# A decoder layer on one core: the mixer's stages in a new order, and its skip term on VectorE

## The chip, the cores and the metric

The kernel runs on one core of one Trainium2 chip. The metric is device time in microseconds (us) of one execution, lower is better. Times before the change: 2463.16, 2448.59 and 2448.85 us, median 2448.85 us.

The core's engines work through queues of their own, in order, and meet at semaphores: TensorE (PE: matmuls; PEld is its weight load), VectorE (DVE), ScalarE (ACT), GpSimd (POOL), and SyncE (SP), which here only issues DMAs.

## The reference, cut to what matters

A batch of 32 sequences of 256 tokens with 256 channels, all float32, goes through three layers: a selective-state mixer, a cross-attention over 77 context rows, and a mixture of eight experts. The change touches the mixer alone:

```
z, xc, Bm, Cm, dtm = split(x @ in_proj_w.T)     # 512, 512, 8, 64, 64 columns
dt  = softplus(Bm + dt_bias)
xh  = silu(causal_conv4(xc)).reshape(.., 8 heads, 64)
a   = exp(dt * A)                                # one decay for a token and a head
h_t = a_t * h_{t-1} + Cm_t (x) xh_t;   y_t = <h_t, dtm_t>     # scan over the tokens
y   = y + xh * D_param                           # the skip term
y   = y * silu(z)
y   = rms_norm(y, norm_w) @ out_proj_w.T
x1  = layernorm(x + y)
```

## The kernel before, in words

`mixer_phase` (lines 119 to 854) takes one sequence, called an item, after another. It does not scan: the decays of all pairs of tokens are made as exponentials of differences of running sums, and the mixer becomes matmuls. Every engine has a list of stages, and `run_steps` (line 80) walks it: in step s a stage of lag g works on item s - g. The order of the list is the order in the engine's queue, so a stage that waits holds up all that stand behind it in its engine. The first and last steps are written out, those between are a hardware loop of two items a turn. There is no planner; the order is written out by hand.

The stages, with the lines where their work stands in the profile:

- TensorE (list at 464): `in_x(0)`, `in_x(1)` (convolution input, into `ps_xc`), `in_bc`, `in_z` (B/C rows and gate), each a product of float32r parts in three matmuls (helper lines 114 to 116); `step_size` (356); `cumulate` (382, running sums); `scores` (391, 392); `decay(0..2)` (404, exponents into `ps_s`); `turn_x` (416, transposes); `mix` (434, 16 matmuls into `ps_y`, each as two instructions); `out(0)`, `out(1)` (output projection, into `p6`); `squares_sum` (461).
- ScalarE (list at 585): `conv_first` (487), `exp_decay(0..2)` (495), `y_high` (503), `softplus` (507, 511), `normalise` (518), `squares` (525), `take_bc` (532), `take_x` (539), `x_high` (545), `take_sums` (557), `silu_z` (564), `cum_high` (570), `silu_conv` (577). Both `silu` stages lie between two loads of a function table.
- VectorE (list at 773): `taps(0..2)` (617, the other three taps of the convolution, four channel blocks each), `bias_dt` (626, 632), `mask_g` (639), `weigh(0..2)` (648), `log_decay` (656, 661), `cum_parts` (672, 678, 681), `join` (690, 699), `residual` (709, 713, 717), `negate` (721).
- GpSimd (list at 852): `skip` (794), `y_low` (804), `inv_std` (838, 842), `add_squares` (811, 815), `x_low` (784), `inv_rms` (832), `spread_cum` (824).
- SyncE (list at 312): `store`, `load_x`, `load_xT_ahead`, and `blank_rows`, three DMAs an item of 780 KB each that fill a scratch tensor of a later layer.

The skip term: GpSimd's `skip` multiplies the convolved input `sx` by `D` into `xd` (two products of 128x512), VectorE's `join` adds `xd` to `ps_y` in place (two sums of 128x512, line 690) and multiplies by the gate into `y` (two more, line 699).

Some tiles exist once: `ps_xc`, `ps_y`, `ps_s` (`in_z`, `decay` and `turn_x` all write it), `p7` (`scores`, `cumulate` and `squares_sum`), `mt`, `to_t`, `to_s`. So one item's work waits for the one before it at several places. In `cum_parts` VectorE writes `cum`, then two products into `to_s`; as soon as `cum` is there GpSimd's `spread_cum` writes `to_t` from it.

Of the kernel before, what the change touches and what calls it, by code (L numbers as in the profile page):

```python
# [118 lines left out]
def mixer_phase(nc, n_seq, signals, following, routing, xT, x, x1, w_in, w_out, norm_w, conv_w, conv_b, A_log, D_cols, dt_bias, masks):  # L119
# [17 lines left out]
    with ExitStack() as ctx:  # L137
# [3 lines left out]
        def sem(name):  # L141
# [46 lines left out]
        to_s_sel = sb("to_s_sel", [ROWS, NT])  # L188
# [5 lines left out]
        xd = sb("xd", [P, MI, L])  # L194
# [52 lines left out]
        s_xlo, s_xd, s_lm, s_ylo, s_add, s_ri, s_ve, s_rs = (  # L247
            sem(n) for n in ("xlo", "xd", "lm", "ylo", "add", "ri", "ve", "rs"))
# [8 lines left out]
        def _(sp):  # L257
# [54 lines left out]
            run_steps(sp, n_seq, [(store, 4), (load_x, 1), (load_xT_ahead, 0), (load_following, 0), (blank_rows, 0)],  # L312
# [4 lines left out]
        def _(pe):  # L317
# [101 lines left out]
            def mix(b):  # L419

                pe.wait_ge(s_xt, b.count(1, 1))
                pe.wait_ge(s_mt, b.count(NB, NB))
                if b.known() and b.value() == n_seq - 1:
                    pe.wait_ge(s_y, b.ago(1).count(2, 2))
                else:
                    pe.wait_ge(s_bcc, b.ago(-1).count(1, 1))
                    pe.wait_ge(s_v, b.ago(-1).count(1, 1))
                    if not b.before(1):
                        pe.wait_ge(s_y, b.ago(1).count(2, 2))
                for m in range(MI):  # L430
                    for c in range(NT):
                        for a in range(2):
                            h = 2 * m + a
                            last = pe.matmul(ps_y[HD * a:HD * a + HD, m, P * c:L], x_t[:, c, HD * h:HD * h + HD],
                                             mt[:, h, 2 * P * c:2 * P + P * c], start=(c == 0), stop=(c == NT - 1))
                    if m % 2:
                        last.then_inc(s_Y, 1)
# [16 lines left out]
            def squares_sum(b):  # L454
# [10 lines left out]
                (in_x(0), 0), (scores, 1), (decay(0), 1), (in_x(1), 0), (decay(1), 1), (in_bc, 0), (step_size, 0),  # L465
                (decay(2), 1), (out(0), 2), (turn_x, 1), (out(1), 2), (squares_sum, 2), (in_z, 0), (cumulate, 0),
                (mix, 1)], spare=2)

        @block.scalar
        def _(act):  # L470
# [9 lines left out]
            def conv_first(b):  # L480

                if not b.before(1):
                    act.wait_ge(s_sx, b.ago(1).count(1, 1))
                for m in range(MI):
                    if m % 2 == 0:
                        act.wait_ge(s_xc, b.count(2, m // 2 + 1))
                    act.activation(conv[:, m, :], ps_xc[:, m, :], ACT.Identity,  # L487
                                   bias=cb[:, m:m + 1], scale=cw[:, m, D_CONV - 1:D_CONV]).then_inc(s_tap, 1)
# [58 lines left out]
            def x_high_next(b):  # L547
                if not (b.known() and b.value() + 1 >= n_seq):
                    x_high(b.ago(-1))
# [22 lines left out]
            def silu_conv(b):  # L572
                act.wait_ge(s_conv, b.count(12, 12))
                if not b.before(2):
                    act.wait_ge(s_T, b.ago(2).count(1, 1))
                    act.wait_ge(s_xd, b.ago(2).count(1, 1))
                act.activation(sx[:, b.par, :, :], conv[:, :, :], ACT.Silu).then_inc(s_sx, 1)
                act.preload_act_table_set(LOG_EXP_SET)

            def keys_high(b):  # L580
# [5 lines left out]
                (exp_decay(0), 1), (y_high, 2), (exp_decay(1), 1), (conv_first, 0), (exp_decay(2), 1), (softplus, 0),  # L586
                (normalise, 3), (squares, 2), (take_bc, 0), (take_x, 1), (x_high_next, 0), (take_sums, 2),
                (keys_high, 1), (silu_z, 0), (cum_high, 0), (silu_conv, 0)], spare=2)

        @block.vector  # L590
        def _(dve):
# [16 lines left out]
            def taps(i):  # L608
                def run(b):

                    for m in range(MI):
# [52 lines left out]
            def cum_parts(b):  # L664

                dve.wait_ge(s_chi, b.count(1, 1))
                if b.before(1):
                    dve.wait_ge(s_sel, 12)
# [7 lines left out]
                if not b.before(1):  # L676
# [3 lines left out]
                                  to_s_sel[32:64, :].unsqueeze(2).to_broadcast([32, NT, P]), ALU.mult)  # L680
# [3 lines left out]
            def join(b):  # L684

                dve.wait_ge(s_xd, b.count(1, 1))
                for half in range(2):
                    dve.wait_ge(s_Y, b.count(2, half + 1))
                    at = (slice(None), slice(2 * half, 2 * half + 2))
                    dve.tensor_tensor(ps_y[at], ps_y[at], xd[at], ALU.add).then_inc(s_t1, 1)  # L690
                dve.wait_ge(s_zs, b.count(1, 1))
                if not b.before(2):
                    dve.wait_ge(s_yhi, b.ago(2).count(1, 1))
                    dve.wait_ge(s_ylo, b.ago(2).count(1, 1))
                    dve.wait_ge(s_sq, b.ago(2).count(1, 1))
                for half in range(2):
                    dve.wait_ge(s_t1, b.count(2, half + 1))
                    at = slice(2 * half, 2 * half + 2)
# [30 lines left out]
            def prep_decay():  # L729
# [25 lines left out]
                dve.tensor_scalar(to_s_sel[:, :], of_block[:, :], sign[:, 0:1], -1.0, ALU.mult, ALU.mult  # L755
# [13 lines left out]
            def keys_low(b):  # L769
# [4 lines left out]
                (join, 2), (residual, 3), (mask_g, 1), (weigh(0), 1), (negate, 3), (weigh(1), 1), (taps(0), 0),  # L774
                (weigh(2), 1), (bias_dt, 0), (taps(1), 0), (log_decay, 0), (taps(2), 0), (cum_parts, 0), (prep_once, 0),
                (keys_low, 2)], spare=2)

        @block.gpsimd
        def _(pool):
# [6 lines left out]

            def skip(b):

                pool.wait_ge(s_sx, b.count(1, 1))
                if not b.before(1):  # L790
                    pool.wait_ge(s_t1, b.ago(1).count(2, 2))
                for half in range(2):
                    at = slice(2 * half, 2 * half + 2)
                    last = pool.tensor_tensor(xd[:, at, :], sx[:, b.par, at, :],
                                              dc[:, at].unsqueeze(2).to_broadcast([P, 2, L]), ALU.mult)
                last.then_inc(s_xd, 1)
# [51 lines left out]
            def x_low_next(b):  # L848
# [1587 lines left out]
```

## Time and profile before

| | us |
|---|---|
| median of the runs | 2448.85 |
| profiled execution | 2449.33 |
| span of its profile | 2447.3 |
| mean granted TensorE clock | 0.922 of 2.4 GHz |

| engine | busy us | share of the span |
|---|---|---|
| PE (PEld) | 2131.4 (1917.9) | 87% (78%) |
| DVE | 1668.8 | 68% |
| ACT | 1386.3 | 57% |
| POOL | 1092.1 | 45% |

The mixer fills about the first 892 us. Its first item reaches `cum_parts` at 22.19 us, its last at 856.43 us. A share of busy time is an average over three layers that have different limits; the rest of the span, from 892 us on, is code that the change does not touch.

### The profile page before, as it was taken

To read this page: it belongs to the slowest core of one execution; us is meant where nothing else is said; L and a number is where in the kernel's file an instruction comes from. 1 tells how busy PE (TensorE), PEld (TensorE's weight loads), DVE (VectorE), ACT (ScalarE), POOL (GpSimd) and SP (SyncE) were. 2 spreads that over 40 slices of the span, in tenths; PEclk is the share of its full clock that TensorE was granted. 3 is DMA by queue.
4 is the path that set the end of the run, shared out by engine and by line. 5 is a ranking of instruction groups with operands and counts; after the bars stand their busy time and mean duration, and the time that the engine had idled before them with its cause. 6 is when DMAs were issued, how large, how long until landed. Compare 5 with 4: busy or idle time off the path is not lost. (4 is left out here: it accounts for less than half of the span.)

```text
span 2447.3 us, 53349 instructions
## 1 busy us (share of the span) xinstructions
PE 2131.4 (87%) x15868; PEld 1917.9 (78%) x15869; DVE 1668.8 (68%) x4452; ACT 1386.3 (57%) x2937; POOL 1092.1 (45%) x1344
## 2 busy tenths in 40 slices
PE   6777777777776769899999999999996999999968
PEld 6766677667766768788888888888885999999944
DVE  7566556655666543366677677677675799999966
ACT  5555555555555553376666666666663555555525
POOL 2443434443444320114344344343343577777767
PEclk9888888888888789999999999999998999999965
DMA  7333323333333015422222222222221877777648
GB/s 270 116 109 139 117 104 107 134 123 104 104 130 130 22 70 203 163 66 83 89 72 73 77 69 77 77 69 75 72 72 63 270 253 259 258 259 260 225 151 288
DMA packets 178777, 330.47 MB, mean 135 GB/s; under 512 B 26300, under 2 KB 52932, under 8 KB 178692
## 3 DMA queue, kind: packets, MB, share of 16 engines
q1 hardware_dynamic: 165732, 293.75, 36.3%
q0 software_dynamic: 12960, 35.67, 3.9%
q8 instruction: 43, 0.70, 0.1%
q14 instruction: 42, 0.34, 0.0%
HBM read 176.20 MB, written 153.15 MB: 135 GB/s over the span
## 5 line engine op out<-in xcount | busy, mean ns | idle before, releaser
L1586 ACT ACTIVATE b_wk_f<-b_ps_s,b_nmx 128x77 f32<-128x77 f32 x1024 | 233.7, 347 | 16.6 <-DVE b_nmx L1632 16.6
L1594 ACT ACTIVATE b_pT<-b_ps_pT 77x1024 f32<-77x1024 f32 x128 | 130.7, 1021 | 142.3 <-PE b_ps_pT L1490 142.3
L2053 ACT ACTIVATE c_hid<-c_ps_h,c_b_c 128x256 f32<-128x256 f32 x284 | 111.3, 475 | 162.9 <-PE c_ps_h L116 162.8
L2183 POOL DMA_INDIRECT made_scratch<-c_o_s,c_to x142 | 160.0, 1127 | 91.2 <-issue 46.0
L672 DVE SCALAR_TENSOR_TENSOR a_cum<-a_p,a_of_part,a_cum_hi 64x256 fp32r<-64x256 f32 x32 | 15.2, 476 | 266.1 <-ACT a_cum_hi L570 266.1
L1857 POOL DMA_INDIRECT sent_scratch<-b_x_t,b_pos x128 | 128.1, 1001 | 141.7 <-DVE b_x_t L1728 101.9
L461 PE MATMUL a_p<-a_one_col,a_s_all 128*128 128x1 f32 x128 | 31.5, 350 | 174.1 <-POOL a_s_all L815 174.1
L1648 DVE TENSOR_TENSOR k_wk_lo<-b_ps_oT,k_wk_lo 128x512 fp32r<-128x512 f32 x128 | 88.0, 687 | 130.5 <-ACT k_wk_lo L1600 130.5
L461 PEld LDWEIGHTS a_p<-a_one_col,a_s_all 128*128 128x128 f32 x128 | 28.8, 313 | 180.3 <-POOL a_s_all L815 100.0
L1575 ACT ACTIVATE b_qT<-b_ps_q,b_bq_s 128x256 f32<-128x256 f32 x256 | 107.5, 471 | 105.6 <-PE b_ps_q L116 104.4
L114 PE MATMUL c_ps_o<-w,c_h_hi 128*128 x568 | 161.5, 284 | 4.7 <-DVE c_h_lo L2088 4.6
L115 PE MATMUL c_ps_o<-w,c_h_hi 128*128 x568 | 160.4, 282 | 0.0
L116 PE MATMUL c_ps_o<-w,c_h_lo 128*128 x568 | 160.3, 282 | 0.0
L1478 PE MATMUL b_ps_s<-b_kz,b_qT 128*128 128x154 f32 x1024 | 155.3, 293 | 5.3 <-ACT b_wk_f L1586 5.2
L617 DVE SCALAR_TENSOR_TENSOR a_conv<-a_ps_xc,a_cw,a_conv 128x254 f32<-128x254 f32 (+2 forms) x384 | 157.9, 472 | 0.6 <-ACT a_conv L487 0.6
L114 PE MATMUL b_ps_out<-b_wo_hi,k_wk_lo 128*128 128x256 f32 x512 | 158.2, 309 | 0.0
L1873 POOL CAST w<-k_c_f 128x256 f32 (+1 forms) x32 | 15.1, 473 | 317.5 <-DMA k_c_f<-in_c_w 317.5
L114 PE MATMUL b_ps_q<-k_wk_hi,b_wq_hi 128*128 128x256 f32 x512 | 153.7, 300 | 2.6 <-DVE k_wk_hi L1624 1.6
L495 ACT ACTIVATE a_e_x<-a_ps_s 128x1024 f32<-128x1024 f32 x96 | 99.1, 1032 | 91.5 <-PE a_ps_s L404 91.5
L824 POOL TENSOR_TENSOR a_to_t<-a_cum,a_to_t_sel 32x1024 fp32r<-32x1024 f32 x32 | 65.7, 2055 | 189.6 <-DVE a_cum L672 189.6
L115 PE MATMUL b_ps_out<-b_wo_lo,k_wk_lo 128*128 128x256 f32 x512 | 144.5, 282 | 0.0
L1478 PEld LDWEIGHTS b_ps_s<-b_kz,b_qT 128*128 128x128 f32 x1024 | 139.4, 188 | 6.0 <-issue 6.0
(311 smaller groups left out, 8234.0 us busy)
## 6 DMA issues: line engine op xcount, KB each, us to landing
sent_scratch<-r_none SPq DMA_DIRECT2D x90, 780.0 KB, 6.2
b_wq_hi<-parts_scratch SPq DMA_DIRECT2D x18, 1024.0 KB
b_wq_lo<-parts_scratch SPq DMA_DIRECT2D x18, 1024.0 KB, 5.1
k_wk_hi<-parts_scratch SPq DMA_DIRECT2D x18, 1024.0 KB
k_wk_lo<-parts_scratch SPq DMA_DIRECT2D x17, 1024.0 KB
d_got<-made_scratch SPq DMA_DIRECT2D x32, 512.0 KB, 4.9
keys_scratch<-k_k_s SPq DMA_DIRECT2D x8, 1232.0 KB, 4.7
b_kz<-keys_scratch SPq DMA_DIRECT2D x64, 154.0 KB, 2.8
```

The lines of the kernel that those rows point to most:

```text
L114: eng.matmul(out, lh, rh, start=start, stop=False)
L115: eng.matmul(out, lh, rl, start=False, stop=False)
L116: return eng.matmul(out, ll, rh, start=False, stop=stop)
L495: act.activation(e_x[:, j, :, :].rearrange("p h t -> p (h t)"), ps_s[:, :, :].rearrange("p b t -> p (b t)"), ACT.Exp).then_inc(s_exp, 1)
L617: dve.scalar_tensor_tensor(out=conv[:, m, by:L], in0=ps_xc[:, m, 0:L - by], scalar=cw[:, m, D_CONV - 1 - by:D_CONV - by], in1=conv[:, m, b ...
L1478: last = pe.matmul(s_scores[:, i, 2 * j:2 * j + 2, :], qT[:, u.par, i, P * j:P * j + P], kz[:, b.par, :, GM * g + i, :], start=True, stop= ...
L1575: last = act.activation(qT[:, u.par, i, :], ps_q[:, L * i:L * i + L], ACT.Identity, bias=bq_s[:, m:m + 1], scale=HD ** -0.5)
L1586: last = act.activation(pe_[:, u.par, c, :], s_scores[:, c // (C // GM), c % (C // GM), :], ACT.Exp, bias=nmx[:, u.par, c:c + 1])
L1594: act.activation(pT[:, u.par, :, :], ps_pT[0:LK, :, :], ACT.Copy).then_inc(s_pTc, 1)
L1857: pool.indirect_dma_start(routing.sent, bass.IndirectOffsetOnAxis(pos[:, b.par, 2 * c + n:2 * c + n + 1], 0), x2_t[:, b.par, c, :], None). ...
L2053: last = act.activation(hid[:, t.par, T * m:T * m + T], ps_h[t.par][:, m // 2, T * (m % 2):T * (m % 2) + T], ACT.Gelu, bias=b1_c[:, head.p ...
L2183: pool.indirect_dma_start(routing.made, bass.IndirectOffsetOnAxis(to[:, t.slot, c:c + 1], 0), o_s[:, t.par, c, :], None).then_inc(s_sent[t ...
```

## The change

1. All five lists have a new order and new lags. A stage's arithmetic is the same, except in the points below. `mix`, `conv_first` and `join` are split into halves, so that other stages stand between them; `residual` is split into `residual` and `moments` (lines 713 and 717).
2. `skip`, its tile `xd` and its semaphore are gone. `join(half)` has one `scalar_tensor_tensor` for each channel block (128x256): `ps_y = sx * D + ps_y`, four an item, in place of two sums of 128x512.
3. The second product into `to_s` (line 681) becomes a `tensor_tensor` against a broadcast column of `to_s_sel`, which gets a third column, in place of a `tensor_scalar`.
4. More steps are written out ahead of the loop (6 or 8 instead of 4), and none are kept back behind it beyond the last lags.

The diff, cut to its core:

```diff
-            run_steps(sp, n_seq, [(store, 4), (load_x, 1), (load_xT_ahead, 0), (load_following, 0), (blank_rows, 0)],
+            run_steps(sp, n_seq, [(store, 4), (load_xT_ahead, 0), (load_x, 2), (load_following, 0), (blank_rows, 0)],
                       spare=2)
...
-            def mix(b):
...
+            def mix(half):
+                def run(b):
+                    if half == 0:
+                        pe.wait_ge(s_xt, b.count(1, 1))
+                        pe.wait_ge(s_mt, b.count(NB, NB))
+                    if b.known() and b.value() == n_seq - 1:
+                        pe.wait_ge(s_y, b.ago(1).count(2, half + 1))
+                    elif half == 0:
+                        pe.wait_ge(s_bcc, b.ago(-1).count(1, 1))
+                    else:
+                        pe.wait_ge(s_v, b.ago(-1).count(1, 1))
+                    for m in (2 * half, 2 * half + 1):
...
             run_steps(pe, n_seq, [
-                (in_x(0), 0), (scores, 1), (decay(0), 1), (in_x(1), 0), (decay(1), 1), (in_bc, 0), (step_size, 0),
-                (decay(2), 1), (out(0), 2), (turn_x, 1), (out(1), 2), (squares_sum, 2), (in_z, 0), (cumulate, 0),
-                (mix, 1)], spare=2)
+                (in_bc, 1), (decay(2), 2), (in_x(1), 1), (out(0), 3), (turn_x, 2), (squares_sum, 3), (out(1), 3),
+                (cumulate, 1), (in_z, 1), (mix(0), 2), (scores, 1), (mix(1), 2), (decay(0), 1), (in_x(0), 0),
+                (decay(1), 1), (step_size, 0)], peel=6)
...
             run_steps(act, n_seq, [
-                (exp_decay(0), 1), (y_high, 2), (exp_decay(1), 1), (conv_first, 0), (exp_decay(2), 1), (softplus, 0),
-                (normalise, 3), (squares, 2), (take_bc, 0), (take_x, 1), (x_high_next, 0), (take_sums, 2),
-                (keys_high, 1), (silu_z, 0), (cum_high, 0), (silu_conv, 0)], spare=2)
+                (conv_first(1), 2), (take_x, 3), (take_sums, 4), (take_bc, 2), (cum_high, 2), (normalise, 5), (silu_z, 2),
+                (x_high_later, 0), (silu_conv, 2), (exp_decay(0), 2), (y_high, 3), (exp_decay(1), 2), (squares, 3),
+                (softplus, 1), (exp_decay(2), 2), (conv_first(0), 1), (keys_high, 2)], peel=8)
...
-                dve.tensor_scalar(to_s[32:64, 1, :], cum[32:64, P:2 * P].bitcast(F32), to_s_sel[32:64, 0:1], -1.0,
-                                  ALU.mult, ALU.mult).then_inc(s_to_s, 1)
...
+                dve.tensor_tensor(to_s[32:64, 1, :], cum[32:64, P:2 * P].bitcast(F32),
+                                  to_s_sel[32:64, NT:NT + 1].to_broadcast([32, P]), ALU.mult).then_inc(s_to_s, 1)
...
-                dve.wait_ge(s_xd, b.count(1, 1))
-                for half in range(2):
...
-                    dve.tensor_tensor(ps_y[at], ps_y[at], xd[at], ALU.add).then_inc(s_t1, 1)
...
+            def join(half):
+                def run(b):
+                    at = slice(2 * half, 2 * half + 2)
+                    if half == 0:
+                        dve.wait_ge(s_sx, b.count(1, 1))
                     dve.wait_ge(s_Y, b.count(2, half + 1))
+                    for m in (2 * half, 2 * half + 1):
+                        dve.scalar_tensor_tensor(out=ps_y[:, m, :], in0=sx[:, b.par, m, :], scalar=dc[:, m:m + 1],
+                                                 in1=ps_y[:, m, :], op0=ALU.mult, op1=ALU.add).then_inc(s_t1, 1)
...
+                    dve.wait_ge(s_t1, b.count(MI, 2 * half + 2))
                     dve.tensor_tensor(y[:, b.par, at], ps_y[:, at], zs[:, b.par, at], ALU.mult).then_inc(s_y, 1)
+                return run
...
             run_steps(dve, n_seq, [
-                (join, 2), (residual, 3), (mask_g, 1), (weigh(0), 1), (negate, 3), (weigh(1), 1), (taps(0), 0),
-                (weigh(2), 1), (bias_dt, 0), (taps(1), 0), (log_decay, 0), (taps(2), 0), (cum_parts, 0), (prep_once, 0),
-                (keys_low, 2)], spare=2)
+                (residual, 3), (weigh(0), 1), (bias_dt, 0), (moments, 3), (weigh(1), 1), (negate, 3), (weigh(2), 1),
+                (log_decay, 0), (taps(0, 0, 1, 2, 3), 0), (taps(1, 0, 1, 2, 3), 0), (cum_parts, 0),
+                (taps(2, 0, 1, 2, 3), 0), (join(0), 1), (mask_g, 0), (join(1), 1), (prep_once, 0), (keys_low, 1)], peel=6)
...
-            def skip(b):
...
             run_steps(pool, n_seq, [
-                (skip, 1), (y_low, 2), (inv_std, 3), (add_squares, 2), (x_low_next, 0), (inv_rms, 2), (spread_cum, 0)],
-                spare=2)
+                (spread_cum, 1), (x_low_later, 0), (y_low, 2), (inv_std, 3), (add_squares, 2), (inv_rms, 2)],
+                peel=6)
```

## Rows read from the trace of the kernel before

**Rows 1.** The page's slices, granted TensorE clock in tenths, forty slices

```profile
PEclk9888888888888789999999999999998999999965
```

**Rows 2.** Windows: stretch, us, busy us (count) per engine, clock, DMA share, GB/s

```profile
14.00:44.50 30.50, 23.06 (x142) 20.80 (x143) 23.15 (x50) 17.52 (x30) 6.67 (x5) 0.83 0.69 247
44.50:65.30 20.80, 17.86 (x146) 16.06 (x144) 15.49 (x27) 14.31 (x22) 10.62 (x9) 1.00 0.93 335
65.30:856.40 791.10, 596.20 (x4120) 542.50 (x4118) 473.12 (x1015) 442.55 (x667) 329.50 (x318) 0.87 0.32 110
856.40:892.00 35.60, 20.44 (x130) 17.17 (x126) 19.54 (x40) 15.81 (x19) 17.14 (x19) 0.77 0.07 23
```

**Rows 3.** Waits, 65.3 to 856.4 us: who waited for whom, us, times, longest

```profile
DVE a_cum L672 <- ACT a_cum_hi L570: 250.9, 29, 8.9
...
PE a_p L461 <- POOL a_s_all L815: 171.9, 29, 6.0
ACT a_v_ex L507 <- DVE a_v_na L632: 125.6, 29, 4.4
```

**Rows 4.** Timeline of VectorE, one step: start, us, what, [idle before]

```profile
447.26 0.48 DVE L672 SCALAR_TENSOR_TENSOR a_cum<-a_p,a_of_part,a_cum_hi 64x256 fp32r<-64x256 f32 x1 [8.81 <-ACT a_cum_hi L570]
...
448.12 1.91 DVE L681 TENSOR_SCALAR a_to_s<-a_cum,a_to_s_sel 32x128 fp32r<-32x128 f32 x1
450.06 1.30 DVE L690 TENSOR_TENSOR a_ps_y<-a_ps_y,a_xd 128x512 f32<-128x512 f32 x2
...
452.59 0.86 DVE L709 SCALAR_TENSOR_TENSOR a_res<-a_p,a_rinv,a_x_f 128x256 f32<-128x256 f32 x2
...
454.82 1.22 DVE L648 SCALAR_TENSOR_TENSOR a_mt<-a_e_x,a_p 128x1024 f32<-128x1024 f32 x1
457.77 0.16 DVE L721 SCALAR_TENSOR_TENSOR a_nm<-a_mv,a_rstd 128x2 f32<-128x2 f32 x1 [1.73 <-POOL a_rstd L842]
...
474.45 0.48 DVE L672 SCALAR_TENSOR_TENSOR a_cum<-a_p,a_of_part,a_cum_hi 64x256 fp32r<-64x256 f32 x1 [8.83 <-ACT a_cum_hi L570]
```

**Rows 5.** Windows cut at TensorE's stages, columns as in rows 2

```profile
449.01:460.75 11.74, 11.06 (x81) 10.05 (x80) 9.80 (x21) 6.12 (x9) 6.33 (x7) 1.00 0.37 124
...
466.78:473.03 6.25, 6.25 (x29) 6.05 (x29) 0.00 (x0) 1.56 (x3) 1.97 (x2) 0.51 0.00 0
473.03:476.20 3.17, 3.17 (x35) 2.61 (x34) 1.71 (x3) 3.05 (x4) 1.10 (x1) 1.00 0.00 0
60.37:63.90 3.53, 3.53 (x30) 3.40 (x30) 0.77 (x2) 1.56 (x3) 1.94 (x2) 1.00 0.76 268
```

**Rows 6.** Timeline of GpSimd in the same step

```profile
447.90 2.04 POOL L824 TENSOR_TENSOR a_to_t<-a_cum,a_to_t_sel 32x1024 fp32r<-32x1024 f32 x1 [6.14 <-DVE a_cum L672]
...
454.30 2.52 POOL L804 TENSOR_TENSOR a_yT_lo<-a_y,a_yT_hi 128x512 fp32r<-128x512 f32 x2 [0.82 <-ACT a_yT_hi L503]
...
464.65 1.27 POOL L811 TENSOR_TENSOR a_s_pair<-a_sq 128x512 f32<-128x512 f32 x1 [6.91 <-ACT a_sq L525]
```

**Rows 7.** Timeline of ScalarE in the same step

```profile
453.17 1.05 ACT L503 ACTIVATE a_yT_hi<-a_y 128x1024 fp32r<-128x1024 f32 x1
```

**Rows 8.** Timelines of VectorE and GpSimd in the first item

```profile
23.05 2.90 DVE L681 TENSOR_SCALAR a_to_s<-a_cum,a_to_s_sel 32x128 fp32r<-32x128 f32 x1
...
22.75 2.12 POOL L824 TENSOR_TENSOR a_to_t<-a_cum,a_to_t_sel 32x1024 fp32r<-32x1024 f32 x1 [1.74 <-DVE a_cum L672]
24.84 2.02 POOL L794 TENSOR_TENSOR a_xd<-a_sx,a_dc 128x512 f32<-128x512 f32 x2
```

**Rows 9.** Line 661: its row (ns min/median/max); the timelines around its longest

```profile
L661 DVE TENSOR_TENSOR a_l_dt<-a_v_sp,a_a_rep x32: 224/225/1194, 19.6 to 845.8; 128x64 f32<-128x64 f32 x32
...
58.39 1.19 DVE L661 TENSOR_TENSOR a_l_dt<-a_v_sp,a_a_rep 128x64 f32<-128x64 f32 x1
...
58.24 1.26 POOL L811 TENSOR_TENSOR a_s_pair<-a_sq 128x512 f32<-128x512 f32 x1 [4.15 <-ACT a_sq L525]
```

**Rows 10.** Line 709, its 64 instructions: ns min/median/max

```profile
L709 DVE SCALAR_TENSOR_TENSOR a_res<-a_p,a_rinv,a_x_f x64: 472/474/483, 70.6 to 888.1; 128x256 f32<-128x256 f32 x64
```

More of the change, by code:

```diff
@@ L245, in mixer_phase @@
                              "to_s"))
-        s_xlo, s_xd, s_lm, s_ylo, s_add, s_ri, s_ve, s_rs = (
-            sem(n) for n in ("xlo", "xd", "lm", "ylo", "add", "ri", "ve", "rs"))
+        s_xlo, s_lm, s_ylo, s_add, s_ri, s_ve, s_rs = (
+            sem(n) for n in ("xlo", "lm", "ylo", "add", "ri", "ve", "rs"))
         N_LOADS = 9
@@ L417, in turn_x @@
                 last.then_inc(s_T, 1)
-            def mix(b):
[L421 to L437, printed above, removed]
+            def mix(half):
[10 more added lines that the diff above has]
+                    for m in (2 * half, 2 * half + 1):
+                        for c in range(NT):
+                            for a in range(2):
+                                h = 2 * m + a
+                                last = pe.matmul(ps_y[HD * a:HD * a + HD, m, P * c:L], x_t[:, c, HD * h:HD * h + HD],
+                                                 mt[:, h, 2 * P * c:2 * P + P * c], start=(c == 0), stop=(c == NT - 1))
+                    last.then_inc(s_Y, 1)
+                return run
             def out(c):
@@ L478, in _, with conv_first @@
             act.activation(a_neg[:, :], a_neg[:, :], ACT.Exp).then_inc(s_whi_a, 1)
[L480 to L488, printed above, removed]
+            def conv_first(half):
+                def run(b):
+                    if half == 0 and not b.before(1):
+                        act.wait_ge(s_sx, b.ago(1).count(1, 1))
+                    act.wait_ge(s_xc, b.count(2, half + 1))
+                    for m in (2 * half, 2 * half + 1):
+                        act.activation(conv[:, m, :], ps_xc[:, m, :], ACT.Identity,
+                                       bias=cb[:, m:m + 1], scale=cw[:, m, D_CONV - 1:D_CONV]).then_inc(s_tap, 1)
+                return run
             def exp_decay(j):
@@ L545, in x_high, with x_high_later @@
                 act.activation(xT_hi[:, b.par, :, :], xT_f[:, b.par, :, :], ACT.Copy).then_inc(s_xhi, 1)
-            def x_high_next(b):
-                if not (b.known() and b.value() + 1 >= n_seq):
-                    x_high(b.ago(-1))
+            def x_high_later(b):
+                if not b.before(1):
+                    x_high(b)
             def take_sums(b):
@@ L606, in prep_out, with taps @@
                                   ).then_inc(s_wout, 1)
-            def taps(i):
+            def taps(i, *ms):
                 def run(b):
-                    for m in range(MI):
+                    for m in ms:
                         if i == 0:
@@ L645, in run @@
                     dve.wait_ge(s_gm, b.count(1, 1))
-                    if not b.before(1) and j == 0:
-                        dve.wait_ge(s_Y, b.ago(1).count(2, 2))
+                    if j == 0:
+                        if b.before(1):
+                            dve.wait_ge(s_wout, MI + 2)
+                        else:
+                            dve.wait_ge(s_Y, b.ago(1).count(2, 2))
                     dve.scalar_tensor_tensor(out=mt[:, :, P * j:P * j + P], in0=e_x[:, j, :, :], scalar=1.0,
@@ L679, in cum_parts @@
                                   cum[32:64, 0:P].bitcast(F32).unsqueeze(1).to_broadcast([32, NT, P]),
[L680 to L698 removed]
+                                  to_s_sel[32:64, 0:NT].unsqueeze(2).to_broadcast([32, NT, P]), ALU.mult)
@@ L785, in x_low @@
                                    ALU.subtract).then_inc(s_xlo, 1)
-            def skip(b):
[L789 to L796, printed above, removed]
             def y_low(b):
```

29 lines of the change are left out of this document (20 added, 9 removed).

## The prediction

> **What bounds the kernel now.** I read the page's slices first: TensorE's clock stays at 0.7 to 0.9 through the first third, where the mixer runs, and near full after it [rows 1]. The windows by stage then show the mixer as 29 equal steps, from the third item's cumulated sums at 65.3 us to the last one's at 856.4 us: 791.1 us, so 27.28 us a step, with TensorE busy 596.2/29 = 20.6 us, VectorE 16.3, ScalarE 15.3, GpSimd 11.4 and the DMA engines at a third [rows 2]. No engine is full, so the loop is bound by waits in queues that go in order. The view of waits names them: TensorE stands 171.9/29 = 5.9 us a step ahead of line 461 (`squares_sum`) for GpSimd's sum of squares; VectorE stands 8.7 us ahead of `cum_parts`, ScalarE 4.3 us ahead of `softplus` [rows 3]. It is one ring: `softplus` waits for `bias_dt`, which stands behind three `weigh`, `negate` and `taps` in VectorE's queue; `squares` stands behind `softplus` on ScalarE; GpSimd waits for `squares`, TensorE for GpSimd; `in_z`, `cumulate` and so the next `cum_parts` stand behind that on TensorE. And it costs twice: after the 5.9 us stand TensorE runs at a granted clock of 0.51, the lower of its two levels (1.2 GHz), and `squares_sum` with `in_z` take 6.25 us; in an early step with a shorter stand the same two took 3.53 us at 1.00 [rows 5].
>
> **The new order, TensorE.** A step's matmul work at full clock is the sum of three windows: `in_x(0)` to `out(1)`, 11.06 us busy; `squares_sum` and `in_z`, 3.53; `cumulate` and `mix`, 3.17 [rows 5]. Together 17.8 us. With 0.2 us for more hand-overs (an estimate; `mix` is now in two pieces) TensorE allows 18.0 us a step.
>
> The new lists take the ring apart. `squares_sum` is for an item whose `squares` stood a whole pass earlier; `bias_dt` comes right after `weigh(0)`; `softplus` is ahead of `exp_decay(2)`; `out(1)`, `in_z`, `mix(0)`, `scores` and `mix(1)`, all ready, fill TensorE while ScalarE, VectorE and GpSimd carry `cumulate` to `decay(0)`. I followed the new queues through one step with the durations of the old rows. At 18.0 us everything is in time but narrowly: `exp_decay(0)` ends some 0.3 us before `decay(1)` is due, and GpSimd's sum some 0.3 us around `squares_sum`. So about 5.9 us of standing, 11.74 - 11.06 = 0.7 us ahead of `out(0)` and 6.25 - 3.53 = 2.7 us of slow clock could go [rows 5].
>
> **VectorE** is what I doubt. Its queue is occupied 27.19 - 8.81 - 1.73 = 16.65 us of a step, start of `cum_parts` to the next, less its two waits [rows 4]. The parts of the change:
> - The skip term. GpSimd loses two products of about 1.0 us each [rows 8]; they were not on the ring (it stood 6.9 us for `squares` alone) [rows 6], so this alone gives 0. VectorE loses two sums in 1.3 us and gets four `scalar_tensor_tensor` of 128x256. The nearest row is `residual`, the same form and shape with one operand in PSUM: two in 0.86 us, so four in 1.7 us [rows 4]. That is +0.4 us. Bounds: 0.3 us if they overlap a little more, 0.6 us if reading and writing PSUM both cost. The form is not stretched beside GpSimd: its longest of 64 is 483 ns [rows 10], and the pair at 452.59 us stood beside GpSimd's product. ScalarE waits for the joins instead of for `xd` before it rewrites `sx`; that is two items away and free.
> - The second product into `to_s`. It takes 1.91 us for 128 columns, ending where GpSimd's `spread_cum` ends (447.90 + 2.04 = 449.94) [rows 4, 6]: VectorE is held as long as GpSimd's instruction lasts. Unheld it would take about 0.3 us, above the 0.225 us of a 64-column product [rows 9]. Does a `tensor_tensor` escape? Line 661 is one, with both inputs in SBUF; it takes 0.225 us everywhere but once, when it was issued 0.15 us into GpSimd's 1.26 us sum and took 1.19, to that sum's end [rows 9]. The new product has both inputs in SBUF and is issued at the same place. I take a gain of 0, bounds 0 and 1.6 us.
>
> The Trainium skill ("SBUF — State Buffer", Who interferes with whom) says that VectorE's `tensor_scalar` can hold or be held through the port pair that it shares with GpSimd, and that a VectorE instruction with two SBUF inputs contends with a GpSimd instruction that reads SBUF. By that rule this edit gains nothing; a reader who only knew that `tensor_tensor` has no two-port mode would count the 1.6 us.
>
> - New meetings of this sort. `y_low` on GpSimd is two products, 2.52 us [rows 6], right behind `y_high` (1.05 us) [rows 7], which follows `join(1)`; it ends 3.7 us after `join(1)`. VectorE meanwhile does `residual` (0.86) and `weigh(0)` (1.22) [rows 4] and reaches the second operation of `bias_dt`, two SBUF inputs, about 2.1 us after `join(1)`. If held to the end of `y_low` it loses about 1.5 us; a held instruction can lose its turn between two of GpSimd's, as when line 681 took 2.90 us through `spread_cum` and half of `skip` [rows 8]. `negate`, two SBUF inputs again, comes due as GpSimd passes from `inv_std` to `add_squares`: held, it loses up to 1.2 us of the 1.27 [rows 6], and `weigh(2)`, `squares_sum` and `cumulate` are late with it. Each lies between 0 and these figures; in the old order GpSimd was idle at both. I take the first whole and half of the second.
>
> VectorE's own round is then 16.65 + 0.4 + 1.5 + 0.6 = 19.15 us, and I add 0.25 us for waits at the split stages: 19.4 us a step, above TensorE's 18.0.
>
> **What is moved.** `store` (256 KB) waits for `normalise`, now one pass later, and stands ahead of the loads in SP's queue; `load_xT_ahead` comes before `load_x` and is issued some 10 us before `x_high` needs it. With three 780 KB fills, two loads and a store, a step moves 110 GB/s x 27.28 us = 3.0 MB, at 19.4 us 155 GB/s; an early stretch of this trace moved 335 [rows 2]. I cost the DMAs at nothing; the cover is these 10 us. Splitting `mix`, `conv_first`, `join` and `residual` adds no instruction but waits. ScalarE's 15.3 us and GpSimd's 11.4 - 2.0 fit in either step.
>
> **The sum.** The first two steps, 43.1 us from the first `cum_parts` at 22.19 to 65.3, I leave as they are: they fill the pipe, and the longer lags there cost what the shorter stands give. The last 35.6 us [rows 2] are one item's latency and stay too. So the mixer's 29 steps become 29 x 19.4 = 562.6 us instead of 791.1: 228.5 us less. From the profiled execution's 2449.3 us, which is within 0.5 us of the median: 2449.3 - 228.5 = 2220.8 us.
>
> **Rivals.**
> - TensorE is the bound at 18.0 us, since VectorE is hardly held: 29 x 18.0 = 522 us, 269 less, 2180 us. For it: each hold depends on tenths of a microsecond of order. Against: VectorE's 17.05 us before any new hold leaves under 1 us of room. 0.22.
> - The clock stays low in part. VectorE's holds reach TensorE as one stand ahead of `squares_sum`; if it falls to 1.2 GHz for `in_z` again, 2.2 us more a step: 21.6 us, 626.4, 2285 us. The stand would be about 1.5 us, against 5.9 now; the step with the shorter stand kept 1.00 [rows 5]. 0.20. Larger stands of another cause, 22 to 26 us a step, 2296 to 2412 us: 0.10.
> - No change: a ring of the same length turns up elsewhere, 26.5 to 28 us a step: 0.03.
> - Slower: the place is the narrow hand-overs around `decay(1)` and `squares_sum`. If each is missed, TensorE stands in many pieces, and the low clock is granted for the whole step. At the ratio of the two windows, 6.25/3.53 = 1.77, 17.76 us of work become 31.4 us: 29 x 31.4 = 911 us, 120 more, 2569 us. It decides from where 17.76 x (1 + 0.77 f) and the stands pass 27.3 us: with 2.5 us of stands at half the work slow. Speaks against it that short stands left the clock full in this trace. 0.03.
> - The change does not do what it says: the fused skip term does, but the product into `to_s` may stay as slow as it was; this is in my forecast already. If it does escape (-1.6 us), the step goes to 18.0 and the first rival's time.
>
> **How the numbers follow.** Forecast 2221 us, chance 0.42. The three likeliest cases, 0.84 together, span 2180 to 2285; with a little for the price of the joins below, the range is 2176 to 2288. A change under 1% (24 us) is what a measurement can't tell from none: chances 0.94 faster, 0.03 within, 0.03 slower.
>
> **What would show it.** In the profile of the changed kernel: starts of line 672's operation 19.4 us apart; TensorE's clock at 1.00 through `in_z`; its wait for the sum of squares under 2 us; the new product into `to_s` near 1.9 us; some operations of `bias_dt` or `negate` far above the 0.16 us of `negate` [rows 4]. Steps under 18.5 us with those unstretched speak for the first rival. A wait of SP's loads, or of `x_high` for a DMA, would prove my cover of transfers wrong; steps above 22 us would prove the walk through the queues wrong.

## The result, and the profile after

The changed kernel takes 2189.9 us (median of 4 runs, 2189.2 to 2195.3) against 2448.9 us for the kernel before beside it; the ratio is 0.894 [0.891, 0.897], so 10.6% of the time is gone. The forecast was 2221 us with a range of 2176 to 2288. The time lies inside the range, 31 us under the forecast and 10 us above what the rival with TensorE as the bound gave, 2180 us, so it is nearer to that rival than to the forecast. The direction and the main cause held; the engine that I named as the new bound did not.

The page of the changed kernel, its line of busy times and its clock slices:

```profile
PE 2056.9 (94%) x15868; PEld 1830.9 (84%) x15869; DVE 1720.9 (79%) x4517; ACT 1393.4 (64%) x2937; POOL 1034.4 (47%) x1280
...
PEclk9999999999979999999999999999979999999955
```

The slices of the mixer, mostly 8 in rows 1, are now at 9 (0.9 or more) up to the slice with its last item. The windows of the changed kernel by stage, columns as in rows 2, are the fill from the first item's cumulated sums to the third's, the 29 steps, and the last item:

```profile
21.73:56.33 34.60, 30.54 (x206) 26.16 (x205) 30.83 (x60) 25.63 (x39) 11.89 (x9) 0.90 0.83 302
56.33:592.50 536.17, 519.38 (x4121) 454.56 (x4121) 522.45 (x1073) 447.02 (x665) 273.57 (x261) 1.00 0.47 167
592.50:631.50 39.00, 23.87 (x159) 19.79 (x158) 24.11 (x49) 18.61 (x23) 15.95 (x17) 0.75 0.12 34
```

The 29 steps went from 791.1 us [rows 2] to 536.2, so from 27.28 to 18.49 us each: 254.9 us. The two steps that fill the pipe went from 43.1 to 34.6 us, 8.5 us less, and the last item's latency from 35.6 [rows 2] to 39.0, 3.4 us more. Together that is 260.0 us; the profiled executions are 2449.3 - 2189.3 = 260.0 us apart, so nothing behind the mixer has changed by more than a fraction of a microsecond on balance. TensorE is busy 519.4/29 = 17.9 us of a step of 18.49, at a granted clock of 1.00 throughout (0.87 in rows 2).

One whole step of VectorE in the changed kernel, from the timeline (start, us, what, idle before in brackets):

```profile
352.25 0.47 DVE L675 SCALAR_TENSOR_TENSOR a_cum<-a_p,a_of_part,a_cum_hi 64x256 fp32r<-64x256 f32 x1
352.75 0.41 DVE L681 TENSOR_TENSOR a_to_s<-a_cum,a_to_s_sel 32x256 fp32r<-32x256 f32 x1
353.09 1.97 DVE L684 TENSOR_TENSOR a_to_s<-a_cum,a_to_s_sel 32x128 fp32r<-32x128 f32 x1
355.10 1.64 DVE L617 SCALAR_TENSOR_TENSOR a_conv<-a_ps_xc,a_cw,a_conv 128x253 f32<-128x253 f32 x4
356.66 0.87 DVE L694 SCALAR_TENSOR_TENSOR a_ps_y<-a_sx,a_dc,a_ps_y 128x256 f32<-128x256 f32 x2
...
358.51 0.88 DVE L694 SCALAR_TENSOR_TENSOR a_ps_y<-a_sx,a_dc,a_ps_y 128x256 f32<-128x256 f32 x2
...
362.14 0.47 DVE L632 SCALAR_TENSOR_TENSOR a_v_na<-a_v_dt 128x16 f32<-128x16 f32 x1
...
364.80 1.24 DVE L728 SCALAR_TENSOR_TENSOR a_nm<-a_mv,a_rstd 128x2 f32<-128x2 f32 x1
365.96 1.21 DVE L651 SCALAR_TENSOR_TENSOR a_mt<-a_e_x,a_p 128x1024 f32<-128x1024 f32 x1
...
370.57 0.47 DVE L675 SCALAR_TENSOR_TENSOR a_cum<-a_p,a_of_part,a_cum_hi 64x256 fp32r<-64x256 f32 x1
```

No row of the whole step, shown or left out, has an idle time in brackets: by this view alone VectorE is full, which is what I had forecast. But three of its instructions are not work of that length. The product into `to_s` (line 684) takes 1.97 us for 128 columns; `bias_dt`'s second operation (632) 0.47 us, and `negate` (728) 1.24 us, which took 0.16 us before [rows 4]. The rows of the two over the whole kernel (ns min/median/max) have the unheld length as their least:

```profile
L632 DVE SCALAR_TENSOR_TENSOR a_v_na<-a_v_dt x32: 175/461/662, 16.2 to 584.1; 128x16 f32<-128x16 f32 x32
...
L728 DVE SCALAR_TENSOR_TENSOR a_nm<-a_mv,a_rstd x32: 160/1234/1241, 69.0 to 629.3; 128x2 f32<-128x2 f32 x32
```

GpSimd's timeline in the same step shows what each of them stood behind:

```profile
352.88 2.05 POOL L822 TENSOR_TENSOR a_to_t<-a_cum,a_to_t_sel 32x1024 fp32r<-32x1024 f32 x1 [2.16 <-DVE a_cum L675]
...
361.29 2.55 POOL L802 TENSOR_TENSOR a_yT_lo<-a_y,a_yT_hi 128x512 fp32r<-128x512 f32 x2 [5.09 <-ACT a_yT_hi L503]
...
364.73 1.29 POOL L809 TENSOR_TENSOR a_s_pair<-a_sq 128x512 f32<-128x512 f32 x1
```

Line 684 ends at 355.06, where GpSimd's `spread_cum` ends (354.93); line 728 at 366.04, where `add_squares` (line 809) ends (366.02). Line 632 ends at 362.61, when only the first of `y_low`'s two products of 1.28 us can be over. TensorE's timeline has one stand in the step, the only row of it with an idle time. It is shown here with the second half of `mix`:

```profile
356.94 1.52 PE L433 MATMUL a_ps_y<-a_mt,a_x_t 128*64 128x256 f32 x16
...
367.41 0.60 PE L460 MATMUL a_p<-a_one_col,a_s_all 128*128 128x1 f32 x4 [0.54 <-DVE a_mt L651]
```

That is `squares_sum`, which stood 5.9 us before [rows 3] and now stands 0.54 us for `weigh(2)`, the instruction right behind the held `negate`. (In 12 of 25 steps the view of waits names GpSimd's sum instead, at 0.65 us. In one of them, at 385.95 us, that sum had ended at 385.51 and `weigh(2)` at 385.85, so `weigh(2)` came last there too.) `mix(1)` ends at 358.46, and VectorE's `join(1)`, which reads what it wrote, starts at 358.51: this hand-over has no room either, though the row shows no idle time. So an engine without idle time and another that is busy 17.9 of 18.49 us both look like the bound. The experiments have to say which one is, and which parts of the change brought the 255 us.

### The profile page after: what moved, and what is told of

It is laid out like the page before. It is cut to its first block and busy times, and to the rows that moved or that the text cites. A ratio compares the mean times of both kernels' runs of the same rounds, so it can differ in the third digit from the quotient of the medians.

```text
span 2187.5 us, 53317 instructions
## 1 busy us (share of the span) xinstructions
PE 2056.9 (94%) x15868; PEld 1830.9 (84%) x15869; DVE 1720.9 (79%) x4517; ACT 1393.4 (64%) x2937; POOL 1034.4 (47%) x1280
## 5 line engine op out<-in xcount | busy, mean ns | idle before, releaser
L802 POOL TENSOR_TENSOR a_yT_lo<-a_y,a_yT_hi 128x512 fp32r<-128x512 f32 x64 | 82.4, 1309 | 168.6 <-ACT a_yT_hi L503 168.6
L114 PE MATMUL b_ps_out<-b_wo_hi,k_wk_lo 128*128 128x256 f32 x512 | 158.2, 309 | 0.0
L114 PE MATMUL b_ps_q<-k_wk_hi,b_wq_hi 128*128 128x256 f32 x512 | 154.3, 301 | 2.6 <-DVE k_wk_hi L1622 1.6
L116 PE MATMUL b_ps_q<-k_wk_hi,b_wq_lo 128*128 128x256 f32 x512 | 143.7, 281 | 0.0
L115 PE MATMUL b_ps_q<-k_wk_hi,b_wq_hi 128*128 128x256 f32 x512 | 143.6, 281 | 0.0
L116 PE MATMUL b_ps_out<-b_wo_hi,k_wk_lo 128*128 128x256 f32 x512 | 143.5, 280 | 0.0
L1501 PE MATMUL b_ps_oT<-b_pT,b_vv 77*64 77x256 f32 x1024 | 138.8, 392 | 0.0
```

Source lines behind the costliest of these rows:

```text
L114: eng.matmul(out, lh, rh, start=start, stop=False)
L115: eng.matmul(out, lh, rl, start=False, stop=False)
L116: return eng.matmul(out, ll, rh, start=False, stop=stop)
L1501: last = pe.matmul(ps_oT[HD * a:HD * a + HD, L * i:L * i + L], vv[:, b.par, at:at + HD], pT[:, u.par, i, L * a:L * a + L], start=True, sto ...
```

## Experiments

Two theories at the start. **The path:** the order gives everything, the skip term and the product into `to_s` give nothing, and what bounds the new step is TensorE plus the one stand behind a held instruction. **The total** (my forecast's): VectorE's whole round is the bound, so every tenth of a microsecond taken from its queue shortens the step.

**The fused skip term alone, in the old order.** The join reads `sx` and multiplies itself; GpSimd's `skip` is gone.

```diff
-  dve.tensor_tensor(ps_y[at], ps_y[at], xd[at], ALU.add)
+  for m in (2 * half, 2 * half + 1):
+      dve.scalar_tensor_tensor(out=ps_y[:, m, :], in0=sx[:, b.par, m, :], scalar=dc[:, m:m + 1],
+                               in1=ps_y[:, m, :], op0=ALU.mult, op1=ALU.add)
...
-  (skip, 1), (y_low, 2), (inv_std, 3), ...
+  (y_low, 2), (inv_std, 3), ...
```

> The old order, with the fused skip term alone: no product on GpSimd, four scalar_tensor_tensor in join. My theory: the order is the whole gain and this part is worth nothing, since join gets 0.4 us longer but y_high stands behind the first exponential until 0.5 us after join anyway: 27.3 us a step, 2449 us. Rival 1: join is on the old ring, 29 x 0.4 = 12 us more, 2461 us. Rival 2: GpSimd's product was in the way, a gain of 10 us or more.

Measured: 2451.1 us, ratio 1.0003 [0.9993, 1.0012]. Its VectorE timeline has the old wait and the old step, 586.96 - 559.76 = 27.20 us:

```profile
559.76 0.47 DVE L671 SCALAR_TENSOR_TENSOR a_cum<-a_p,a_of_part,a_cum_hi 64x256 fp32r<-64x256 f32 x1 [8.80 <-ACT a_cum_hi L569]
...
586.96 0.47 DVE L671 SCALAR_TENSOR_TENSOR a_cum<-a_p,a_of_part,a_cum_hi 64x256 fp32r<-64x256 f32 x1 [8.84 <-ACT a_cum_hi L569]
```

In the old order the fused skip term is worth nothing: neither GpSimd's products nor the joins were on the ring.

**The skip term back on GpSimd, in the new order.** The same edit undone in the changed kernel: `(skip, 1)` stands ahead of `y_low`, and VectorE adds 128x512 at a time.

```diff
-  (spread_cum, 1), (x_low_later, 0), (y_low, 2), ...
+  (spread_cum, 1), (x_low_later, 0), (skip, 1), (y_low, 2), ...
```

> The new order with the skip term as before: GpSimd's two products, ahead of y_low, and VectorE's two sums of 128x512 (one in each half of join). If VectorE's queue is the bound of the new loop, 0.4 us less on it gives 18.1 us a step, 12 us less than the changed kernel, 2178 us. If TensorE is the bound: as the changed kernel, 2190 us. If GpSimd's 2.0 us push y_low back onto the path: 2195 to 2210 us.

and, on the same chip, the changed kernel once more:

> The changed kernel itself, on the chip of the others of this call: 2190 us.

Measured: 2187.3 us, 0.8934 [0.8921, 0.8947], against 2192.5 us, 0.8942 [0.8929, 0.8956]: not to be told apart. VectorE has less to do (two sums of 0.69 us in place of four operations of 0.44), GpSimd has more, and the step is 18.45 us against 18.48. By the total it should have been 0.4 us shorter, less the 0.08 us by which `bias_dt`'s second operation grew (434 to 517 ns in the mean). That speaks against the total. The two profiled executions of the changed kernel, 2189.3 and 2197.2 us, differ behind the mixer: its last `cum_parts` stands at 592.5 us in both.

**Only ScalarE's `squares` moved, in the old order.** One list entry goes ahead of `softplus`.

```diff
-  (exp_decay(2), 1), (softplus, 0), (normalise, 3), (squares, 2), (take_bc, 0), ...
+  (exp_decay(2), 1), (squares, 2), (softplus, 0), (normalise, 3), (take_bc, 0), ...
```

> The old order with one stage moved: on ScalarE squares stands ahead of softplus instead of behind softplus and normalise. If the ring squares - sum of squares - in_z was the bound and the low clock a part of its price: squares_sum goes 4.9 us earlier, but in_z then waits for take_x, which stands behind softplus, so it starts 2.3 us earlier. If TensorE stays at 1.00: 2.3 us less for in_z as well, 22.7 us a step, 2316 us. If it falls all the same: 25.0 us a step, 2382 us. Rival, that this wait was not the bound: 2449 us.

Measured: 2369.1 us, 0.9673 [0.9658, 0.9689], a step of 24.40 us in the mean of the 29. That lies between the two cases of the expectation and nearer to the one in which the clock falls. TensorE's timeline shows two stands where there was one, and the matmuls behind the second at 0.41 us where at full clock they take 0.28; the window over them has a granted clock of 0.72:

```profile
566.90 0.58 PE L461 MATMUL a_p<-a_one_col,a_s_all 128*128 128x1 f32 x4 [1.09 <-POOL a_s_all L815]
570.33 0.55 PE L114 MATMUL a_ps_s<-a_xT_hi,k_wk_hi 128*128 128x256 f32 x1 [2.85 <-ACT a_x_t L539]
570.68 0.42 PE L115 MATMUL a_ps_s<-a_xT_lo,k_wk_hi 128*128 128x256 f32 x1
...
571.00:576.00 5.00, 5.00 (x34) 4.62 (x35) 0.00 (x0) 2.25 (x3) 1.81 (x2) 0.72 0.00 0
```

`squares` is early now, but `take_x` still stands behind `softplus` on ScalarE and frees the PSUM that `in_z` writes. So the ring is cut at one link only, and most of the stand moves to the next.

**VectorE's `bias_dt` moved, in the old order, alone and with `squares`.**

```diff
-  (weigh(0), 1), (negate, 3), (weigh(1), 1), (taps(0), 0), (weigh(2), 1), (bias_dt, 0), (taps(1), 0), ...
+  (weigh(0), 1), (bias_dt, 0), (negate, 3), (weigh(1), 1), (taps(0), 0), (weigh(2), 1), (taps(1), 0), ...
```

> The old order with one stage moved: on VectorE bias_dt stands right behind weigh(0) instead of behind weigh(2). softplus, and with it normalise, squares, take_bc and take_x behind it on ScalarE, start some 4 us earlier. If the old ring was all that bound the loop: squares_sum 4.3 us earlier, in_z at the full clock (2.2 us), 20.4 to 20.8 us a step, 2249 to 2260 us. If the clock stays low: 22.8 us, 2319 us. Rival, that many stages had to move and one gives no more than squares alone did: 2370 us or above.

> The old order with both stages moved, squares ahead of softplus on ScalarE and bias_dt behind weigh(0) on VectorE. squares_sum then waits for weigh(2) alone, 1.1 us; with in_z at the full clock 19.6 to 19.8 us a step, 2226 to 2232 us, so some six sevenths of the whole change's gain by two moved stages. Rival, the rest of the new order (halved mix and joins, longer lags) carries a good part: above 2280 us.

Measured: 2248.6 us, 0.9178 [0.9163, 0.9194], and 2226.8 us, 0.9088 [0.9073, 0.9104]. The steps are 20.54 and 19.78 us in the mean. With `bias_dt` alone, here are TensorE's stand ahead of `squares_sum`, the 6 us behind it, and the 6 us behind the same stand one step later (1.52 us, up to 383.77). Then the stand with both moves and the window behind it:

```profile
361.96 0.61 PE L461 MATMUL a_p<-a_one_col,a_s_all 128*128 128x1 f32 x4 [1.53 <-POOL a_s_all L815]
...
361.96:367.96 6.00, 6.00 (x38) 5.62 (x40) 3.17 (x9) 2.44 (x4) 1.93 (x2) 0.72 0.53 187
383.77:389.77 6.00, 6.00 (x57) 5.53 (x58) 4.12 (x12) 3.91 (x6) 2.36 (x3) 1.00 0.49 173
```

```profile
373.02 0.60 PE L461 MATMUL a_p<-a_one_col,a_s_all 128*128 128x1 f32 x4 [1.22 <-DVE a_mt L648]
...
373.00:378.50 5.50, 5.47 (x49) 5.05 (x51) 3.90 (x12) 3.62 (x6) 1.95 (x2) 1.00 0.58 206
```

With `bias_dt` alone the clock fell in 7 of the 29 steps, which take about 21.6 us where the others take 20.1 to 20.3; the stand is 1.5 us in all of them. With both moves it fell in 3, which take about 0.1 us longer than the like steps beside them (every second step is 0.4 us longer than the one between).

This is the ring of the prediction, shown: moving the stage that it began with brings 2448.0 - 2248.6 = 199 us of the 259, and the second move 22 more. Two list entries give 221 us, six sevenths of the whole change, with none of its split stages, longer lags or arithmetic. The last 37 us (2226.8 to 2189.9) belong to the rest of the new order, and no run takes them apart. With both moves TensorE still stands about 0.8 us a step ahead of `out(0)` for `y_low` and 1.1 to 1.2 us ahead of `squares_sum`; of the two the changed kernel has 0.54 us left, ahead of `squares_sum`.

**The product into `to_s` as `tensor_scalar` again,** in the changed kernel:

```diff
-  dve.tensor_tensor(to_s[32:64, 1, :], cum[32:64, P:2 * P], to_s_sel[32:64, NT:NT + 1].to_broadcast([32, P]), ALU.mult)
+  dve.tensor_scalar(to_s[32:64, 1, :], cum[32:64, P:2 * P], to_s_sel[32:64, 0:1], -1.0, ALU.mult, ALU.mult)
```

> The changed kernel with the second product into to_s as tensor_scalar again. Theory, both forms are held for as long as GpSimd's spread_cum lasts: 1.91 us instead of 1.97, 18.4 us a step, 2188 to 2190 us. Rival, the new form had freed VectorE in part: slower, up to 2200 us.

Measured: 2190.6 us, 0.8951 [0.8934, 0.8968]. Both forms are held, every one of the 32. The tile's row (ns min/median/max) in the changed kernel and in this one:

```profile
L684 DVE TENSOR_TENSOR a_to_s<-a_cum,a_to_s_sel x32: 1973/1975/1978, 22.6 to 593.4; 32x128 fp32r<-32x128 f32 x32
```

```profile
L684 DVE TENSOR_SCALAR a_to_s<-a_cum,a_to_s_sel x32: 1908/1911/1912, 22.8 to 593.3; 32x128 fp32r<-32x128 f32 x32
```

**The hold itself taken away.** GpSimd's `spread_cum` waits for the product into `to_s` rather than for the sums that both read, so the two no longer meet.

```diff
-  pool.wait_ge(s_wn, b.count(1, 1))
+  pool.wait_ge(s_to_s, b.count(1, 1))
```

> The changed kernel; GpSimd's spread_cum waits for the products into to_s, not for cum, so that they no longer meet. If VectorE's queue is the bound: the product takes about 0.3 us instead of 1.97, and the step falls until TensorE's 17.9 us of work bind: 29 x 0.55 = 16 us less, 2174 us. If TensorE is the bound already: 2190 us. If spread_cum, 0.6 us later, is on the path to decay(0): up to 18 us more, 2208 us.

Measured: 2190.5 us, 0.8939 [0.8924, 0.8953]. VectorE's timeline in this kernel:

```profile
354.80 0.88 DVE L694 SCALAR_TENSOR_TENSOR a_ps_y<-a_sx,a_dc,a_ps_y 128x256 f32<-128x256 f32 x2 [1.17 <-PE a_ps_y L433]
...
357.10 0.88 DVE L694 SCALAR_TENSOR_TENSOR a_ps_y<-a_sx,a_dc,a_ps_y 128x256 f32<-128x256 f32 x2 [0.35 <-PE a_ps_y L433]
...
363.40 1.24 DVE L728 SCALAR_TENSOR_TENSOR a_nm<-a_mv,a_rstd 128x2 f32<-128x2 f32 x1
...
370.02 0.27 DVE L684 TENSOR_TENSOR a_to_s<-a_cum,a_to_s_sel 32x128 fp32r<-32x128 f32 x1
```

The product takes 0.27 us, so 1.7 us of VectorE's round are free, and neither the time nor the step (18.49 us) moves. The freed time stands at once as waits of the two joins for `mix`, 1.17 and 0.35 us. The theory of the total falls here. And the ring that is left can be read: `join(1)` waits for `mix(1)` on TensorE; behind it on VectorE come `residual`, `weigh(0)`, `bias_dt`, `moments`, `weigh(1)`, `negate`, `weigh(2)`; TensorE's `squares_sum` waits 0.53 us for that `weigh(2)`, and `mix(1)` of the next pass stands behind `squares_sum`.

**`negate` moved away from GpSimd's sum,** behind the first taps, alone and together with the edit before:

```diff
-  (weigh(1), 1), (negate, 3), (weigh(2), 1), (log_decay, 0), (taps(0, 0, 1, 2, 3), 0), ...
+  (weigh(1), 1), (weigh(2), 1), (log_decay, 0), (taps(0, 0, 1, 2, 3), 0), (negate, 3), ...
```

> The changed kernel with negate behind taps(0) on VectorE, where GpSimd has finished add_squares. If VectorE's queue is the bound: negate takes 0.16 us instead of 1.23, and weigh(2), for which TensorE waits ahead of squares_sum, ends 1.2 us earlier; down to TensorE's work, 17.9 us a step, 2174 us. If the bound is elsewhere: 2190 us.

> Both edits. VectorE's round would be 18.4 - 1.7 - 1.1 = 15.6 us. If TensorE's work is the floor: no more than either alone, 17.9 us a step, 2172 us. If they add up: 2165 us or less.

Measured: 2179.7 us, 0.8901 [0.8888, 0.8914], and 2177.8 us, 0.8890 [0.8878, 0.8903]. The first kernel's VectorE and TensorE, and the second's window over the steps (they end at 581.8 us; the window runs 10 us further):

```profile
361.68 0.15 DVE L728 SCALAR_TENSOR_TENSOR a_nm<-a_mv,a_rstd 128x2 f32<-128x2 f32 x1
364.09 0.48 DVE L675 SCALAR_TENSOR_TENSOR a_cum<-a_p,a_of_part,a_cum_hi 64x256 fp32r<-64x256 f32 x1 [0.70 <-ACT a_cum_hi L570]
...
360.92 0.60 PE L460 MATMUL a_p<-a_one_col,a_s_all 128*128 128x1 f32 x4 [0.18 <-POOL a_s_all L813]
```

```profile
56.00:592.00 536.00, 526.69 (x4173) 459.28 (x4173) 457.42 (x1090) 448.74 (x674) 272.57 (x263) 1.00 0.47 168
```

`negate` takes 0.15 us instead of 1.24, and although 1.1 us went out of the ring, the step lost only 0.33 us (18.49 to 18.16, the same in both kernels): TensorE's own work, 17.9 us a step, stops it. In the window of the second kernel TensorE is busy 526.7 of 536.0 us, 98%. Taking the other hold away as well adds 0.1 of a per cent, which the intervals do not separate from nothing. The kernel with both edits is the fastest of all that ran, 0.5% under the changed kernel (0.8890 against 0.8938 and 0.8942).

**The same extra operation at two places.** From the kernel without the first hold (2190.5 us) VectorE gets a memset of an unused 128x1024 tile in every step, once behind `cum_parts`, once between `negate` and `weigh(2)`:

```diff
+  def more(b):
+      dve.memset(extra[:, :], 0.0)
...
   one kernel:    ..., (cum_parts, 0), (more, 0), (taps(2, 0, 1, 2, 3), 0), (join(0), 1), ...
   the other:     ..., (weigh(1), 1), (negate, 3), (more, 0), (weigh(2), 1), ...
```

> The changed kernel with spread_cum behind the products into to_s (run before, 2190 us), and about 1 us of work more on VectorE a step (a memset of an unused 128x1024 tile) between cum_parts and taps(2). If TensorE is the bound and this stretch of VectorE's queue has 1.2 us of slack ahead of join(0): no change, 2190 us. If VectorE's total is the bound: 29 x 1.0 = 29 us more, 2219 us.

> The same kernel and the same 1 us memset, placed between negate and weigh(2). If TensorE's wait for weigh(2) ahead of squares_sum is the one place where VectorE binds: 29 us more, 2219 us. If VectorE's place does not matter: the time of the kernel before it in this list.

Measured: 2186.4 us, 0.8929 [0.8914, 0.8944], at the first place, and 2246.1 us, 0.9173 [0.9157, 0.9188], at the second. The same operation, 0.91 us in its row, cost nothing at one place (the step is 18.48 us) and 56 us at the other, where the step is 20.47 us, 1.98 more. At the first place:

```profile
350.49 0.91 DVE L669 MEMSET a_extra<- 128x1024 f32 x1 [0.28 <-issue]
```

At the second, TensorE's timeline around one step, and the window behind its stand:

```profile
376.23 0.58 PE L461 MATMUL a_p<-a_one_col,a_s_all 128*128 128x1 f32 x4 [1.67 <-issue]
...
378.28 0.41 PE L115 MATMUL a_p<-a_wo_lo,a_yT_hi 128*128 128x256 f32 x1
...
378.84 1.12 PE L382 MATMUL a_p<-a_mk,a_l_dt 128*64 128x256 f32 x2
...
376.20:382.20 6.00, 5.97 (x33) 5.02 (x34) 5.09 (x15) 3.10 (x7) 1.21 (x2) 0.72 0.51 190
```

The stand grew from 0.53 to 1.67 us here, as the memset and its 0.16 us of idle explain. The other half of the cost is the clock. The 6 us behind the stand have a granted clock of 0.72, matmuls of `out(1)` take 0.41 us in place of 0.28 and `cumulate` 1.12 in place of 0.65. The clock falls like this in 19 of the 29 steps; in the other ten it stays at 1.00. Over all 29, TensorE's idle time grew from 16.7 to 46.3 us and its busy time, for the same work, from 519.5 to 547.4: some 30 us of standing and 28 us of slow clock. The price of a hold on the path is therefore not its length alone.

## Why the prediction was right, and where it was not

**The time: inside the range, but not by the forecast's sum.** Of the 31 us between forecast and result 26 are the step (19.4 forecast, 18.49 measured, 29 times) and 5 the ends. The range held the result because it reached down to the rival with TensorE as the bound, which had a chance of 0.22.

**The ring of the old order: right.** Two moved list entries that cut it give 221 of 259 us. The gain has the three parts that were named, 5.9 us of standing (now 0.54), 0.7 us ahead of `out(0)`, and 2.7 us of slow clock (now 1.00 throughout).

**TensorE's floor: right.** 18.0 us were forecast; busy are 17.9 us, and the best kernels step at 18.16. One reason given for the new order does not hold, though. The prediction has `squares` a whole pass ahead of `squares_sum`. In the step above, ScalarE's `squares` runs from 362.09 to 363.14, GpSimd's two sums from 364.73 to 366.83, and `squares_sum` reads them at 367.41, all in one pass. On ScalarE `squares` now stands ahead of `softplus`, and the hand-over has only the few tenths of a microsecond that the same paragraph names further on.

**The skip term at 0: right in both orders.** The fused operations came at 0.87 and 0.88 us a pair, where the row of `residual` [rows 4] gave 0.86; over 128 of them the longest is 491 ns, so this form with one operand in PSUM is not stretched.

**The product into `to_s` at a gain of 0: right,** 1.975 us against 1.91 [rows 4]. That is what follows from the rule of the Trainium skill ("SBUF — State Buffer", Who interferes with whom) on which the prediction drew, and the trace agrees. In its table of rules, the same page of the Trainium skill (Summary: rules for kernel authors) says of VectorE and GpSimd run together: "Schedule whichever is off the critical path". Here the runs agree too: this hold of 1.7 us was off the path and free, the one of 1.1 us on `negate` was on it and cost about 10 us.

**VectorE as the bound at 19.4 us: wrong,** in a size and in its logic.
- The size: the term "1.5 us, `bias_dt`'s second operation held to the end of `y_low`". It measured 0.47 us instead of 0.175, so 0.29 us. VectorE got its turn between `y_low`'s two products; I had taken the first item as the model, where line 681 lost its turn between `spread_cum` and `skip` and got it only between `skip`'s two products [rows 8]. The term for `negate` was 0.6 us and measured 1.07, the upper bound. The 0.25 us for waits at the split stages did not come: no row of the step has one. With the measured sizes my own sum gives 16.65 + 0.4 + 0.3 + 1.1 = 18.45 us, which is the step that ran, and 2449.3 - 29 x 8.83 = 2193 us.
- The logic: that sum being equal to the step does not make VectorE the bound. The round without the first hold is 1.7 us shorter, the step is the same. In the changed kernel the ring from `mix(1)` over half of VectorE's queue to `squares_sum` is as long as VectorE's whole round, within what the rows can tell, and when VectorE alone is relieved, the ring still decides. (`join(1)` starts 0.05 us behind the end of `mix(1)`.) I had added up all holds of the engine without asking which of them lie between a release by TensorE and an answer to it.

**The low clock in `in_z` (0.20): did not come,** since the stand stayed at 0.54 us. The mechanism exists, though: a stand of 1.5 to 1.7 us in each step brought a part of it back in two experiments, in 7 and in 19 of 29 steps, and in the others of the same kernels it did not. With the hold on `bias_dt` at its forecast 1.5 us, 1.2 us more on the ring, the stand would have been that of the memset on the path; as an estimate, that run's 2246 us, still 39 us short of this rival's 2285.

**DMAs at nothing: right.** They moved 167 GB/s over the steps (155 forecast for a longer step), and in the view of waits over the steps no wait of `x_high` for a transfer appears. **The ends, taken as unchanged: wrong by a little.** The fill became 8.5 us shorter and the last item 3.4 us longer, 5 us together. No run takes the fill apart, so which of the new lags or split stages shortened it stays open.

## What to carry to other kernels

In a loop of in-order queues, don't sum an engine's round and compare it with the step: list what lies between the moment when another engine releases it and the moment when it answers, for only that stretch is on the ring; putting one extra operation at two places of the queue can show which stretch that is. An engine without any idle time in its timeline can be hiding slack as held instructions, so look for operations far longer than their size asks for before calling it full. And before a loop is reordered as a whole, move single stages that stand behind work they don't need: here two entries gave six sevenths of the gain.

## What the runs showed of the hardware

- A held VectorE instruction can get its turn at the border between two back-to-back GpSimd instructions (`bias_dt`, 0.47 us beside `y_low`'s two products, median of 32 461 ns, longest 662), where the product held in the first item of the kernel before lost its turn at one border and got it at the next (2.90 us [rows 8]). What decides it was not tried.
- Tiny operations are held for as long as large ones: `negate`, 128x2 elements, took 1.23 us in the median of 32 behind GpSimd's sum of 1.29 us, and 0.15 us without it.
- The same short stand cost clock in some steps and not in others of one kernel. With `bias_dt` alone moved, TensorE stood 1.51 to 1.53 us in each step; the clock was below 1.00 in 7 of 29 steps (0.72 over the 6 us behind the stand) and at 1.00 in the rest. With the memset on the path it stood 1.45 to 1.68 us, and the clock fell in 19 of 29. With both stages moved, behind stands of 1.0 to 1.2 us, the 6 us were at 1.00; in three steps the clock had fallen ahead of `squares_sum`, behind the 0.92 us ahead of `out(0)`. So the length of one stand does not tell whether the clock falls, and a single step picked from a trace can mislead either way.
- VectorE's memset of 128x1024 fp32 has 0.91 us in its row. Between `negate` and `weigh(2)` it moved the end of `weigh(2)` from 1.13 to 2.16 us behind the end of `negate`, so it cost the queue 1.03 us.
